# Moving vector work, position patches and K/V fetches inside an attention and expert layer on eight cores

## The chip, the cores and the metric

The kernel runs on all eight cores of one Trainium2 chip, four cores to a die. Each core runs the same program on its own half of one sequence. The metric is the device time of the slowest core, in microseconds. The engines are named as in the profile: PE (TensorE, matrix multiplications), ACT (ScalarE), DVE (VectorE), POOL (GpSimd, here little more than a queue that issues DMAs) and SP (SyncE, the other queue that issues DMAs). Each engine runs its own instruction list in order, and the engines meet at semaphores.

## The reference

Input x is 4 x 4096 x 1024. One layer is computed, with layer norms in front of both parts:

```python
qkv = (x @ Wqkv.T + bqkv)                       # x layer-normed; 16 heads of 64
content = einsum('bhik,bhjk->bhij', q, k) / sqrt(64)
rp  = einsum('bhik,rk->bhir', q, Wr) + br       # 257 relative positions
pos = take_along_axis(rp, clip(j - i, -128, 128) + 128)
out = softmax(content + pos) @ v                # added to x
# mixture of experts on layernorm(x): 2 shared and 16 routed, top 4
shared = sum gelu(x @ up_s.T) @ down_s.T
gate = top-4 of softmax(x @ router_w.T)
routed = sum (gelu(x @ up_r.T) * gate) @ down_r.T
x = x + shared + routed
```

## The kernel before

A core owns 2048 queries and needs the keys and values of all 4096 positions of its sequence. It projects q, k and v for them, writes them to HBM, and then runs attention in 32 groups. Group g covers 512 queries (block g % 4) of one pair of heads (chunk ch = g // 4), in 32 steps of 128 keys. A step is a score product for both heads (`tensor_qk`), an exponential of 128 x 1024 on ACT, and a value product into the PSUM banks OA and OB (`tensor_pv`), which runs three steps behind. The score banks SP0 to SP2 are handed round; before PE writes a bank again, its last reader must have finished (`tensor_bank`).

Far keys get their position logit from two extra contraction rows, the e rows. Near keys (the band, 6 steps of each group: 12, 13, 14, 20, 22 and 30, in group 0 the last six) need one value per diagonal. For these, PE computes the position logits of group g + 1 during group g, at steps 14, 17, 21 and 24 (`tensor_rp`; group 1 at steps 12, 15, 18 and 21 of group 0). DVE copies them out of the score banks (`vector_rp`, eight rows; the drain on L769 signals each), SP writes them to HBM and reads them back skewed (`sync_pos`: L281, L285), and PE adds them in with identity products. For the first and the last query block of a head pair (g % 4 is 0 or 3) one 128 x 128 piece has to be corrected, because the core's half of the sequence ends there: `vector_patch` (L788, L791, the drain on L794) waits for the positions to land and rewrites the piece in place. PE waits for it at the first band step of a group with g % 4 = 0 and at the last band step of a group with g % 4 = 3.

After a group, `vector_out` copies OA and OB out (L881, L883), and `vector_finish` normalises: step 0 and step 1 are one reciprocal each on 64 x 512 (L860, L862), step 2 is two products, step 3 adds to x_own. `vector_bias_rows` turns the far-key logits of one block of 512 queries into e rows in four operations; SP stores them (`sync_e_store`).

In what order things happen is written out by hand. SP issues, for group g + 1, the q rows (L259), the e rows (L273), in every fourth group one 1 MB piece of x_own (L294), and then the positions; it begins when PE has finished the scores of group g - 1, and the position write waits for the eight evictions. The two stores of e rows 2 and 3 stand in SP's list after the first piece of x_own and ahead of the position write of group 1. POOL fetches K and V of head pair ch (four DMAs, L384 and L390) into one of two buffers, when the value products that used the buffer are done; the fetch is first read in group 4 ch.

The experts run over two halves of the core's tokens (th = 0, 1). Expert e has eight up-projections, each followed by a GELU on ACT and, for routed experts (e from 2), a gate product on DVE (`vector_act`, L992). The 16 down-projections of expert e - 1 come after the up-projections of expert e; DVE adds each to x_own (`vector_down`, L1001) and so frees one of four PSUM banks. The activations stand in four buffers between ACT and DVE. The finishes of the last two attention groups, 30 and 31, are placed inside this stage.

Of the kernel before, what the change touches and what calls it, by code (L numbers as in the profile page):

```python
# [15 lines left out]
NKC, NQT, NE, ED = 32, 16, 18, 512  # L16
NG = 32
# [50 lines left out]
def up_at(th, e, i):  # L68

    if e < 2:  # L70
        return th * 144 + i // 4 * 8 + e * 4 + i % 4
    return th * 144 + e * 8 + i
# [27 lines left out]
def build_program():  # L100
# [115 lines left out]
    def sems(names):  # L216
        return [es.enter_context(nc.semaphore(n)) for n in names.split()]
# [19 lines left out]
    t_qk, s_exp, t_pv, t_oa, v_oa, v_ob, v_epf = sems("t_qk s_exp t_pv t_oa v_oa v_ob v_epf")  # L237
# [157 lines left out]
    def gpsimd_program(E):  # L395
        E.dma_start(out=wraug[0:64, :], in_=wrpadT.ap()).then_inc(d_w, 16)
        E.dma_start(out=wedge[:, :].rearrange("p (f c) -> p f c", f=8),
                    in_=wedge_i.ap()).then_inc(d_w, 16)
        E.dma_start(out=wrt_sb[:, :].rearrange("p (c r) -> p c r", c=8),
                    in_=bass.AP(wrtT, 0, [[16, 128], [128 * 16, 8], [1, 16]])).then_inc(d_wrt, 16)  # L400
        for dst, src, sem in ((wk, wkT, d_wk), (wq, wqT, d_wq), (wv, wvT, d_wv)):
            for c in range(8):
                E.dma_start(out=dst[:, c * 1024:(c + 1) * 1024],
                            in_=src.ap()[c * 128:(c + 1) * 128, :]).then_inc(sem, 16)

        E.memset(big1[64:68, 16384:24576], 1.0)
        E.drain()
        E.memset(vaug[0].rearrange("p (k c) -> p k c", c=192)[:, :, 64:128], 1.0)
        E.drain().then_inc(p_ones, 1)
        E.wait_ge(d_vst[0], 16 * 8)  # L410
        E.wait_ge(d_vst[1], 16 * 8)
        gpsimd_v_load(E, 0, 0, 16, d_va[0])
        E.wait_ge(t_v, 48)
        E.memset(big1[64:66, 0:8192], 1.0)
        E.drain().then_inc(p_ones, 1)
        E.wait_ge(v_xln, 8)
        E.memset(big1[64:66, 8192:16384], 1.0)
        E.drain().then_inc(p_ones, 1)
        E.wait_ge(d_vst[0], 16 * 14)
        E.wait_ge(d_vst[1], 16 * 14)  # L420
        gpsimd_v_load(E, 0, 16, 28, d_va[1])

        E.wait_ge(d_kst[0], 16 * 23)
        gpsimd_k_load(E, 0)
        E.wait_ge(d_vst[0], 16 * 16)
        E.wait_ge(d_vst[1], 16 * 16)
        gpsimd_v_load(E, 0, 28, 32, d_va[2])
        for i in range(4):
            E.wait_ge(d_kst[i], 16 * 24)
        E.wait_ge(d_e, 64)  # L430
        E.memset(vaug[1].rearrange("p (k c) -> p k c", c=192)[:, :, 64:128], 1.0)
        E.drain().then_inc(p_ones, 1)
        for ch in range(1, 8):
            E.wait_ge(t_pv, max(4 * (ch - 1), 1) * NKC)
            gpsimd_k_load(E, ch)
            gpsimd_v_load(E, ch, 0, 32, d_v[ch % 2])
        for th in range(2):
            for e in range(NE):
                n = th * NE + e

                if n == 0:
                    E.wait_ge(t_pv, 28 * NKC)
                elif n == 1:
                    E.wait_ge(d_rpw, 16 * NG)
                    E.wait_ge(v_patch, 16)
                else:
                    E.wait_ge(t_u, up_at((n - 2) // NE, (n - 2) % NE, 7) + 1)
                E.dma_start(out=wup[e % 2].rearrange("p (c q) -> p c q", c=8),
                            in_=bass.AP(wupT, e * D * ED, [[ED, 128], [128 * ED, 8], [1, ED]])
                            ).then_inc(d_wu[e % 2], 16)  # L450
                if n == 0:
                    E.wait_ge(t_qk, 31 * NKC)
                elif n == 1:
                    E.wait_ge(t_pv, NG * NKC)
                else:
                    E.wait_ge(t_d, down_at((n - 2) // NE, (n - 2) % NE, 15) + 1)
                E.dma_start(out=wdn[e % 2].rearrange("p (c q) -> p c q", c=4),
                            in_=bass.AP(wdnT, e * D * ED, [[D, 128], [128 * D, 4], [1, D]])
                            ).then_inc(d_wd[e % 2], 16)
# [311 lines left out]
    def vector_edges(E, g):  # L771

        if g % 4 in (0, 3):
            j, ecol = (0, 384) if g % 4 == 0 else (3, 128)
            E.drain()
            for hh in range(2):
                E.tensor_copy(scal[:, 24 + hh:25 + hh],
                              rpsb[:, (hh * 4 + j) * 512 + ecol:(hh * 4 + j) * 512 + ecol + 1])
            E.drain()

    def vector_patch(E, g):

        if g % 4 in (0, 3):
            j, p, col = (0, 0, 0) if g % 4 == 0 else (3, 2, 1)
            E.wait_ge(d_pos[g % 2], 16 * (g // 2 + 1))
            for hh in range(2):
                at = (hh * 4 + j) * 384 + p * 128
                E.tensor_scalar(ptmp, pos[g % 2][:, at:at + 128], scal[:, 24 + hh:25 + hh],  # L788
                                nbr[:, col:col + 1], ALU.subtract, ALU.mult)
                E.drain()  # L790
                E.tensor_scalar(pos[g % 2][:, at:at + 128], ptmp, scal[:, 24 + hh:25 + hh],  # L791
                                None, ALU.add)
                E.drain()
            E.drain().then_inc(v_patch, 1)  # L794
# [41 lines left out]
    def vector_bias_rows(E, blk, steps=range(4)):  # L836

        lo, hi = blk * 512, (blk + 1) * 512
        ET = f32c[0:64, lo:hi]
        for k in steps:  # L840
            if k == 0:
                E.tensor_scalar(ET, sqn[:, lo:hi], scal[0:64, 18:19], scal[0:64, 5:6],
                                ALU.mult, ALU.add)
                E.drain()
            elif k == 1:
                E.tensor_sub(ET, edg[:, lo:hi], ET)
                E.drain()
            elif k == 2:
                E.tensor_copy(ebf[:, lo:hi], ET)
                E.drain()  # L850
            else:
                E.tensor_sub(ebf[:, 2048 + lo:2048 + hi], ET, ebf[:, lo:hi])
                E.drain().then_inc(v_e, 1)
# [149 lines left out]
    def vector_program(E):  # L1003
# [29 lines left out]
        for s_i in range(8):  # L1033
            n_g = pr_base[s_i + 1] - pr_base[s_i]
            for u in range(n_g + 8):
# [14 lines left out]
                if u < n_g:  # L1050
                    g = pr_base[s_i] + u
# [20 lines left out]
        vector_bias_rows(E, 1)  # L1072
        vector_rp(E, 0)
        vector_edges(E, 0)
        vector_bias_rows(E, 2)
        vector_bias_rows(E, 3)
        for g in range(NG - 2):
            vector_rp(E, g + 1)
            if g == 0:
                vector_patch(E, 0)  # L1080
            vector_edges(E, g + 1)
            vector_out(E, g)
            vector_finish(E, g, [0, 1])
            vector_patch(E, g + 1)
            vector_finish(E, g, [2, 3])
        vector_rp(E, NG - 1)
        vector_edges(E, NG - 1)
        E.wait_ge(t_qk, 28 * NKC)
# [13 lines left out]
        for th in range(2):  # L1102
            if th:
                for i in range(16):
                    vector_down(E, 0, NE - 1, i)
            for e in range(2):
                for i in range(8):
                    vector_down(E, th, e, i)
            if th == 0:
                for k in range(7):  # L1110
                    vector_route(E, 0, k)
            for i in range(8, 16):
                vector_down(E, th, 0, i)
            if th == 0:
                vector_gateT(E, 0)
            for i in range(8, 16):
                vector_down(E, th, 1, i)
            for e in range(2, NE):
                for i in range(8):
                    vector_act(E, th, e, i)  # L1120
                    if th == 0 and e == 3 and i % 2:
                        vector_finish(E, NG - 2, [i // 2])
                    if th == 0 and i % 2:
                        if e in (6, 7, 8):
                            vector_ln2(E, 2, (e - 6) * 4 + i // 2)
                        if e in (10, 11, 12):
                            vector_ln2(E, 3, (e - 10) * 4 + i // 2)
                        if e in (14, 15) and (e - 14) * 4 + i // 2 < 7:
                            vector_route(E, 1, (e - 14) * 4 + i // 2)
                if th == 0 and e == NE - 1:  # L1130
                    vector_gateT(E, 1)
                if th == 0 and e == 2:
                    vector_finish(E, NG - 1)
                if e > 2:
                    for i in range(16):
                        vector_down(E, th, e - 1, i)
# [214 lines left out]
```

## Time and profile before

| | |
|---|---|
| median of 3 runs | 2484.74 us (2484.36 to 2485.48) |
| the profiled execution | 2486.89 us, span of its slowest core (core 4) 2485.4 us |
| PE busy | 2362.0 us, 95% of the span |
| DVE busy | 1444.5 us, 58% |
| ACT busy | 1318.0 us, 53% |
| POOL busy | 136.7 us, 5% |

The profile is one execution, and the rows below are of its slowest core. Shares are averages over the projections (to about 400 us), attention (to about 1450 us) and the experts. In a timeline row the number in brackets is the idle time of the engine ahead of the instruction, and behind the arrow stands what ended it. An L number is a line of the kernel; all matrix multiplications go through one helper on L463, so they are told apart by the tiles they write and read (SP, OA, OB are PSUM banks; `big` holds q, k, position and weight tiles, `f32s` values and weights, `edgt` the copied OA and OB). The clock PEclk is what was granted to PE: 1.00 is 2.4 GHz, 0.50 is 1.2 GHz.

### The profile page before, as it was taken

The numbers are of one execution on the slowest core, as the hardware profiler recorded it, in microseconds if no ns is written. First come the engines' busy times: TensorE is split into PE (matmuls) and PEld (weight loads), VectorE is DVE, ScalarE is ACT, GpSimd is POOL, SyncE is SP. The second block draws the span as 40 slices with busy tenths as digits, with TensorE's granted clock in tenths as the row PEclk, the third lists the DMA queues.
The fourth block names the chain that finished last, engine by engine and source line by source line (L and its number), as shares of the span: only waits on it lengthen the run. The fifth ranks groups of instructions, "written<-read, shape, count | busy, mean of one in ns | idle before, by whom it ended". The sixth has DMA issues, their size and how long they took to land.

```text
span 2485.4 us, 38083 instructions; the slowest of 8 cores (2460.7 to 2485.4 us)
## 1 busy us (share of the span) xinstructions
PE 2362.0 (95%) x11860; PEld 1096.6 (44%) x11860; DVE 1444.5 (58%) x2411; ACT 1318.0 (53%) x1604; POOL 136.7 (5%) x144
## 2 busy tenths in 40 slices
PE   1999998999899999999999998999999999999999
PEld 0444443544444444444444443444444444444444
DVE  3565574555545554555555687576766645556556
ACT  1443434999899998999999941222221111111110
POOL 3000020000000000000000000000000000000000
PEclk8999998999999998999999999999999999999999
DMA  9332414543433423343433326444554574555563
GB/s 179 126 106 97 139 64 121 129 111 95 111 95 90 107 80 82 94 108 95 111 95 94 87 34 102 77 77 79 92 93 77 85 143 71 99 84 80 82 99 92
DMA packets 188386, 241.25 MB, mean 97 GB/s; under 512 B 9666, under 2 KB 141826, under 8 KB 186148
## 3 DMA queue, kind: packets, MB, share of 16 engines
q0 software_dynamic: 64816, 98.94, 23.8%
q1 hardware_dynamic: 123380, 139.87, 20.2%
q8 instruction: 108, 1.77, 0.3%
q14 instruction: 82, 0.67, 0.1%
HBM read 257.42 MB, written 63.50 MB: 129 GB/s over the span
## 4 chain that ended last, share of the span: by engine, by line
PE 78%; DVE 7%; DVEq 6%; DMA 5%; issue 2%; ACT 2%; SPq 1%; ACTq 0%; POOL 0%; POOLq 0%
PE SP L463 54%; PE OA L463 12%; PE OB L463 12%; DVEq L863 2%; DVE edgt L860 2%; DMA big<-e_hbm 1%; DVEq L884 1%; DMA f32s<-wupT 1%; DVE big L992 1%; DMA rp_hbm<-f32s 1%; DMA big<-q_hbm 1%; DMA f32c<-brpad 1%; DVE f32s L765 0%; ACT f32c L1190 0%; DMA k_hbm<-bfc 0%
## 5 line engine op out<-in xcount | busy, mean ns | idle before, releaser
L1234 ACT ACTIVATE bfc<-SP 128x1024 bf16<-128x1024 f32 x1024 | 964.8, 1048 | 88.8 <-PE SP L463 79.2
L463 PE MATMUL SP<-big 66*128 66x512 bf16 (+4 forms) x3008 | 788.7, 356 | 35.1 <-DVEq L794 12.6
L463 PE MATMUL SP<-big,f32s 128*128 128x512 bf16 x2880 | 640.5, 380 | 12.9 <-DVE x_own L1001 5.6
L1190 ACT ACTIVATE f32c<-SP 128x512 f32<-128x512 f32 x256 | 152.5, 597 | 680.9 <-PE SP L463 656.2
L463 PEld LDWEIGHTS SP<-big,f32s 128*128 128x128 bf16 x2880 | 280.9, 98 | 357.1 <-issue 22.4
L463 PEld LDWEIGHTS SP<-big 66*128 66x128 bf16 (+1 forms) x3008 | 274.4, 98 | 370.0 <-issue 148.8
L463 PE MATMUL OB<-bfc,f32s 128*128 128x512 bf16 x1024 | 392.2, 383 | 6.6 <-DVE edgt L883 6.6
L463 PE MATMUL OA<-bfc,f32s 128*128 128x512 bf16 x1024 | 394.0, 385 | 0.3 <-DVE edgt L881 0.2
L992 DVE TENSOR_TENSOR big<-f32c,bfc 128x512 bf16<-128x512 f32 x256 | 175.8, 691 | 252.9 <-ACT f32c L1190 249.5
L765 DVE CAST f32s<-SP 128x257 bf16<-128x257 f32 x256 | 110.0, 430 | 225.0 <-PE SP L463 198.0
L1001 DVE TENSOR_TENSOR x_own<-x_own,SP 128x512 f32<-128x512 f32 x288 | 194.2, 686 | 71.8 <-PE SP L463 70.1
L463 PE MATMUL SP<-big,x_own 128*128 128x512 bf16 x768 | 179.3, 381 | 17.2 <-DVEq L829 17.2
L881 DVE COPY edgt<-OA 128x512 f32<-128x512 f32 x31 | 21.4, 692 | 221.3 <-PE OA L463 221.3
L463 PEld LDWEIGHTS OB<-bfc,f32s 128*128 128x128 bf16 x1024 | 101.2, 99 | 103.5 <-issue 19.1
L463 PEld LDWEIGHTS OA<-bfc,f32s 128*128 128x128 bf16 x1024 | 99.4, 97 | 97.8 <-issue 14.9
L463 PEld LDWEIGHTS SP<-big,x_own 128*128 128x128 bf16 x768 | 75.4, 98 | 109.0 <-issue 19.4
L463 PE MATMUL SP<-x_own,big 128*128 128x512 bf16 x512 | 119.9, 379 | 1.5 <-DVE f32s L1064 1.3
L1001 DVE TENSOR_TENSOR x_own<-x_own,OB 128x512 f32<-128x512 f32 x144 | 99.0, 687 | 23.5 <-PE OB L463 23.5
L1001 DVE TENSOR_TENSOR x_own<-x_own,OA 128x512 f32<-128x512 f32 x144 | 99.0, 687 | 22.9 <-PE OA L463 22.8
L463 PE MATMUL SP<-iden_bf,big 128*128 128x128 bf16 x768 | 107.1, 221 | 0.0
L860 DVE RECIPROCAL edgt<-edgt 64x512 f32<-64x512 f32 x31 | 103.8, 3348 | 3.2 <-issue 0.4
L862 DVE RECIPROCAL edgt<-edgt 64x512 f32<-64x512 f32 x31 | 103.7, 3347 | 0.4
(151 smaller groups left out, 1726.0 us busy)
## 6 DMA issues: line engine op xcount, KB each, us to landing
f32s<-wupT POOLq DMA_DIRECT2D x36, 1024.0 KB, 12.8
rp_hbm<-f32s SPq DMA_DIRECT2D x32, 1024.0 KB, 4.6
big<-rp_hbm SPq DMA_DIRECT2D x32, 768.0 KB, 5.3
big<-wdnT POOLq DMA_DIRECT2D x18, 1024.0 KB, 8.2
f32s<-wdnT POOLq DMA_DIRECT2D x18, 1024.0 KB, 8.3
big<-q_hbm SPq DMA_DIRECT2D x64, 256.0 KB, 6.2
x_own<-xT SPq DMA_DIRECT2D x4, 2048.0 KB, 11.2
big<-xT SPq DMA_DIRECT2D x4, 2048.0 KB, 11.0
```

What stands on the lines that cost most here:

```text
L463: return E.matmul(dst, lhsT, rhs, start=start, stop=stop, skip_group_check=True)
L765: E.tensor_copy(rpsb[:, r * 512 + 128:r * 512 + 385], lg)
L860: E.reciprocal(rec[0:64, :], o[0][64:128, :])
L862: E.reciprocal(rec[64:128, :], o[1][0:64, :])
L863: E.drain()
L881: E.tensor_copy(o[0], OA[:, :]).then_inc(v_oa, 1)
L884: E.drain()
L992: E.tensor_mul(act[e % 2][:, ec * 1024 + jp * 512:ec * 1024 + (jp + 1) * 512], gel[(r_i * 8 + i) % 4], gbc[r_i % 2][:, jp * 512:(jp + 1) * ...
L1001: E.tensor_add(x_own[:, at:at + 512], x_own[:, at:at + 512], DN[d % 4]).then_inc(v_d, 1)
L1190: E.activation(dst, UP[u % 2], AF.Gelu).then_inc(s_u, 1)
L1234: E.activation(pch[c % 4], SP[qk_bank[c][0]][:, :], AF.Exp).then_inc(s_exp, 1)
```

## The change

Five places are edited; no operation is added or removed.

- The patch of group g + 1 moves from behind both reciprocals of group g's finish to between them.
- Bias rows 2 and 3 move from ahead of the evictions of group 1's position logits to behind them and behind the patch of group 0.
- The K and V fetch of head pair 1 waits for the end of group 1 instead of group 0; those of pairs 2 to 7 wait for six more value products, that is six steps into the group instead of at its start.
- The finish of group 30, inside expert 3, follows activations 1, 4, 6 and 7 instead of 1, 3, 5 and 7.
- The finish of group 31 goes from behind expert 2 into expert 4, in the same four places.

```diff
         for ch in range(1, 8):
-            E.wait_ge(t_pv, max(4 * (ch - 1), 1) * NKC)
+
+            E.wait_ge(t_pv, 2 * NKC if ch == 1 else 4 * (ch - 1) * NKC + 6)
             gpsimd_k_load(E, ch)
             gpsimd_v_load(E, ch, 0, 32, d_v[ch % 2])
...
         vector_rp(E, 0)
         vector_edges(E, 0)
-        vector_bias_rows(E, 2)
-        vector_bias_rows(E, 3)
         for g in range(NG - 2):
             vector_rp(E, g + 1)
             if g == 0:
                 vector_patch(E, 0)
+                vector_bias_rows(E, 2)
+                vector_bias_rows(E, 3)
             vector_edges(E, g + 1)
             vector_out(E, g)
-            vector_finish(E, g, [0, 1])
+            vector_finish(E, g, [0])
             vector_patch(E, g + 1)
-            vector_finish(E, g, [2, 3])
+            vector_finish(E, g, [1, 2, 3])
...
                     vector_act(E, th, e, i)
-                    if th == 0 and e == 3 and i % 2:
-                        vector_finish(E, NG - 2, [i // 2])
+                    if th == 0 and e in (3, 4) and i in (1, 4, 6, 7):
+                        vector_finish(E, NG + e - 5, [(1, 4, 6, 7).index(i)])
...
-                if th == 0 and e == 2:
-                    vector_finish(E, NG - 1)
```

## Rows read from the trace of the kernel before

**Rows 1.** The page's first line: span of the slowest core, and of all.

```profile
span 2485.4 us, 38083 instructions; the slowest of 8 cores (2460.7 to 2485.4 us)
```

**Rows 2.** Waits of PE, 399 to 1600 us: total us, times, longest.

```profile
PE SP L463 <- DVEq L794: 12.6, 7, 1.9
PE SP L463 <- DVEq L769: 10.7, 10, 4.8
PE SP L463 <- DMA big<-e_hbm: 6.7, 3, 3.0
...
PE SP L463 <- DVE x_own L1001: 5.9, 2, 4.9
PE SP L463 <- DMA big<-q_hbm: 3.6, 1, 3.6
...
PE SP L463 <- ACT f32c L1190: 2.0, 1, 2.0
```

**Rows 3.** Busy time by stretch (groups 3 and 4): length, engines, clock, DMA.

```profile
508.13:539.75 31.62, 30.59 (x174) 15.02 (x173) 18.09 (x37) 30.02 (x33) 0.00 (x0) 1.00 0.26 73
539.75:573.14 33.39, 30.64 (x174) 14.90 (x173) 17.88 (x35) 30.14 (x33) 4.48 (x4) 1.00 0.60 136
```

**Rows 4.** The same view, two stretches after waits; the 0.50 and 0.51 are PEclk.

```profile
422.50:432.70 10.20, 10.20 (x27) 3.89 (x27) 3.28 (x12) 5.12 (x5) 1.81 (x1) 0.50 0.49 164
...
811.60:815.00 3.40, 3.40 (x18) 1.97 (x16) 1.21 (x4) 2.02 (x3) 0.00 (x0) 0.51 0.76 166
```

**Rows 5.** Timeline of DVE, groups 0 and 4: start, us, operation, [idle before].

```profile
414.95 0.54 DVE L842 TENSOR_SCALAR f32c<-f32c,scal 64x512 f32<-64x512 f32 x1
...
419.48 0.68 DVE L852 TENSOR_TENSOR f32s<-f32c,f32s 64x512 bf16<-64x512 f32 x1
...
541.13 3.35 DVE L860 RECIPROCAL edgt<-edgt 64x512 f32<-64x512 f32 x1
...
549.20 0.29 DVE L791 TENSOR_SCALAR big<-f32c,scal 128x128 bf16<-128x128 f32 x1
```

**Rows 6.** Tile view of rp_hbm, group 1's position read, issued at 441.45.

```profile
DMA to landing us min/median/max: 5.1/5.1/5.1
```

**Rows 7.** Timeline of PE, groups 0 to 4, instructions after a wait or at a band.

```profile
399.62 1.01 PE L463 MATMUL SP<-big 66*128 66x512 bf16 x2 [3.05 <-DMA big<-e_hbm]
...
455.18 0.22 PE L463 MATMUL SP<-big 66*128 66x128 bf16 x1
...
522.44 0.59 PE L463 MATMUL SP<-big 66*128 66x512 bf16 x2 [0.73 <-DVEq L769]
...
549.97 0.22 PE L463 MATMUL SP<-big 66*128 66x128 bf16 x1 [1.91 <-DVEq L794]
...
553.63 0.38 PE L463 MATMUL SP<-wraug,big 68*128 68x257 bf16 x2 [0.62 <-DMA big<-e_hbm]
```

**Rows 8.** The page's DMA issues: count, KB each, median us to landing.

```profile
big<-rp_hbm SPq DMA_DIRECT2D x32, 768.0 KB, 5.3
...
big<-q_hbm SPq DMA_DIRECT2D x64, 256.0 KB, 6.2
```

**Rows 9.** Tile view of rp_hbm, group 4's position read, issued at 537.94.

```profile
DMA to landing us min/median/max: 8.4/8.4/8.4
```

**Rows 10.** Timeline of the issuing queues, start of group 4.

```profile
538.40 1.45 SPq L259 DMA_DIRECT2D big<-q_hbm  x2
...
540.41 1.08 POOL L384 DMA_DIRECT2D big<-k_hbm  x2 [88.20 <-PE OB L463]
```

**Rows 11.** Timelines of PE and DVE, expert 4.

```profile
1560.89 15.70 PE L463 MATMUL SP<-big,f32s 128*128 128x512 bf16 x72
...
1565.35 0.69 DVE L992 TENSOR_TENSOR big<-f32c,bfc 128x512 bf16<-128x512 f32 x1 [1.03 <-ACT f32c L1190]
```

**Rows 12.** Tile view of q_hbm, q rows of group 3, issued 476.3 and 476.9.

```profile
DMA to landing us min/median/max: 8.3/8.7/9.1
```

**Rows 13.** Tile view of q_hbm, q rows of group 9, issued 664.9 and 665.6.

```profile
DMA to landing us min/median/max: 7.8/12.2/16.7
```

## The prediction

> **What bounds the kernel now.** I read the page first. The slowest core spans 2485.4 us [rows 1], and TensorE is busy for 95% of that, so time can only come from its idle gaps and from stretches in which its clock is halved. Next come the waits of TensorE from the start of attention to early in the feed-forward stage [rows 2]: 12.6 us in seven waits for the drain of the logit patch, 10.7 us in ten for the eviction of the position logits (one of them 4.8), 10.3 us for the DMAs that bring q and e rows, 7.9 us in the feed-forward stage for VectorE and the activations behind it. Third, stretches cut at the OA copies (L881), one per attention group [rows 3]. A quiet group takes 31.6 us with TensorE busy for 30.6; group 4 takes 33.4. ScalarE is busy for 30.0 and 30.1 of them, so a quiet group can fall by at most about 1.5 us before the exponentials bound it. Fourth, the granted clock after the gaps [rows 4]. It falls to 0.5, which is 1.2 of 2.4 GHz, in three stretches of 10.2 us that follow the 4.8 us wait and two of the row waits, and in five of 3.4 us: three at patch waits, two at the feed-forward waits. TensorE is busy all through them, so half of each is lost: 5.1 or 1.7 us.
>
> Times below are for core 4, in us after that group's OA copy where they carry a plus.
>
> **A. Bias rows 2 and 3.** In the first group VectorE runs eight bias-row operations from 414.95 to 420.16, ahead of the first evictions of the next group's position logits [rows 5]. TensorE needs a bank back and stands 4.8 us, then runs 10.2 us at half clock. The edit puts these 5.2 us after all eight evictions and the patch of group 0; the next thing there is the group's OA copy. Gain: 4.8 less some 0.2 (the eviction itself) plus 5.1, so 9.7. What is late next is SP's queue: the two e stores wait for the bias rows and stand ahead of the position write and read of group 1. Those leave some 1.8 us sooner than now (9.9 sooner for the evictions, 8.1 later for patch, bias rows and store issues), while TensorE comes 9.9 sooner. Today's slack is from 441.45 + 5.1 [rows 6] to 455.18 [rows 7], 8.6 us, which leaves about 0.5. I charge 0.5 (bounds 0 and 3): **9.2**. At worst, with the clock still falling, A gives 1.6.
>
> **B. The patch between the reciprocals.** In group 4 the reciprocals run from +1.38 to +8.1 and the last patch operation ends at +9.74 [rows 5]. TensorE resumes at 549.97 after 1.9 [rows 7], so it was ready for the first band step at +8.3. One reciprocal (3.35) less ahead of it ends the patch at +6.4: all seven waits go. The same operations still stand ahead of the next evictions (both reciprocals, patch, two products, the sum), so that chain ends no earlier. In the groups whose patch does not hold TensorE it then waits 0.73 at 522.44 for those evictions [rows 7]. Once the patch wait is gone, its seven groups must meet the same 0.73. Idle gained: 12.6 - 7 x 0.73 = 7.5. The three 3.4 us stretches at these waits go too, as the group with the 0.73 wait holds clock 1.00 [rows 3]: 5.1. **12.6** together (bounds 0, if the eviction wait takes over all of it, and 17.7). The condition is that the positions have landed when the first reciprocal ends, +4.73. Their read is issued at 537.94, -1.8, and lands in 5.3 at the median [rows 8], +3.5; it took 8.4 beside the K/V load [rows 9], +6.6.
>
> **C. K/V loads six steps into the group (ch 2 to 7).** Today the four DMAs leave POOL at 540.41, +0.7 [rows 10]. In group 4 TensorE waits 0.62 more at 553.63 for e rows [rows 7]. Of the 10.3 us in [rows 2], 3.05 is the entry wait at 399.62 [rows 7] and stays; 7.2 us falls in groups 4, 8 and 16, with two 10.2 us stretches of half clock. Six steps at four 0.216 us matmuls (72 take 15.7 [rows 11], 15.5 without the last one's overlap) move the load by 5.2 to +5.9. By then the q rows, issued from -1.4 [rows 10] with a median of 6.2 [rows 8], are landing. TensorE is ready for them at 553.63 - 0.62 - 1.91 = 551.10, +11.35. POOL has nothing else queued before the expert weights, and the data is first read four groups later, so the later issue delays nobody. Both the waits and the stretches should go: 7.2 + 10.2 = **17.4** (bounds 0 and 17.4). Should the load come so late that it meets the next position write, B's condition suffers one group on.
>
> **D. The last two finishes in the feed-forward stage.** The finish of group 31 now runs whole (two reciprocals, three more operations) after expert 2, then that of group 30 inside expert 3. It costs 2.0 + 4.9 idle [rows 2] and two stretches of 3.4, together 10.3. After the change each expert, 3 and 4, carries one finish after activations 1, 4, 6 and 7. I lay expert 4's operations out from the rows: activation 1 ends at 1566.04 and one follows every 1.73 [rows 11]; with 3.35 after 1 and again after 4, 1.4 after 6 and 0.9 after 7 the first down-projection sum ends at 1579.65. TensorE ends its eight up-projections at 1560.89 + 8 x 1.727 = 1574.7 and needs the fourth bank back after four 0.864 us projections, 1578.15: a wait of 1.65 with the semaphore, in each of the two experts. Of the seven patch waits of 1.8, three brought a 3.4 us stretch, so I add 2 x 3/7 x 1.7 = 1.5. ScalarE's casts after expert 5 wait for all 32 finishes; the last now comes within expert 4, still ahead of them. Gain 10.3 - 3.3 - 1.5 = **5.5** (bounds: -3.2 with a 10.2 us stretch after each, 10.3 with no wait).
>
> **E. K/V load of ch 1 moved to the end of group 1.** There it meets what C takes it away from: the q and e rows of group 3, issued just ahead of it, and the 1 MB x_own fetch that SP issues in every fourth group. Beside the fetch alone the q rows took 8.3 and 9.1 us instead of 6.2 [rows 12]; beside a K/V load alone up to 16.7 [rows 13]. No group has both, so the cost is bounded: 0, since most groups with a load lost nothing, to 5.5 (group 8, 3.6 + 1.9) + 2.8 (the fetch) + 5.1 (clock) = 13.4. The nearest rows are groups 4 and 8, where rows arrived 2.5 and 5.5 us after TensorE would have been ready: 4.0 on average, 2.6 of clock on average (none and 5.1), and half of the 2.8 for the fetch: a **loss of 8**.
>
> **The sum.** 9.2 + 12.6 + 17.4 + 5.5 - 8 = 36.7; 2485.4 - 36.7 = 2448.7 in the span. The profiled execution took 2486.9, 1.5 outside the span, so 2450.2; the median shown is 2.1 below that execution, so **2448**. The sum is the slowest core's; the others span down to 2460.7 [rows 1] and run the same edits, so I take none to overtake it.
>
> **Rivals.** (1) *The load of ch 1 hides.* Equal turns, or the luck of the later groups: E is 0, 2440. For it: most loaded groups show no row wait. Against: groups 4 and 8, and the extra fetch. (2) *The eviction wait takes the patch wait's place in full.* B gives nothing: 2460.7. For it: VectorE's chain is as long as before. Against: 0.73, not 1.8, in the groups that have it today. (3) *The clock falls elsewhere.* Idle time goes but half-clock stretches stay as long as before: 5.1 + 5.1 + 10.2 + 1.9 lost, 2470. For it: a wait of 1.8 sometimes brings a fall and sometimes none. Against: no 0.73 wait did. (4) *Positions late at the patch: slower.* It decides at +4.73. If the K/V load still overlaps the read and it lands at +6.6 [rows 9], VectorE stands 1.9 with a reciprocal and the evictions behind it; the eviction wait grows to 2.6 in seven groups. That is 18.2 + 5.1 idle instead of 17.7, and seven stretches of 3.4 instead of three, 6.8; C gives nothing, A and D stay, E costs 8: 5.6 + 6.8 - 9.2 - 5.5 + 8 = 5.7 longer, 2490.
>
> **How the numbers follow.** Forecast 0.56 (own range 2441 to 2457), (1) 0.20, (2) 0.12, (3) 0.08, (4) 0.04. The range 2437 to 2464 leaves out (4), most of (3) and the edge of (1). Within 0.2% is 2479.8 to 2489.7, about what a measurement tells from no change; only halves of (4) reach it or pass it. Faster 0.95, same 0.02, slower 0.03.
>
> **What would show it.** Right: no 4.8 us wait and clock 1.00 in the first group; no TensorE wait for the patch drain, but about fourteen eviction waits of 0.73; group 4 at 31.5 instead of 33.4, and so with the other groups that have a load; two waits near 1.65 at the down-projections of experts 2 and 3; a new row wait in group 2. Wrong: VectorE idle before the patch (rival 4), eviction waits above 1 us (2), half clock without a wait ahead (3), no wait in group 2 (1). The forecast fails as a whole if TensorE's gaps go and the span stays, for then something else bounds the group.

## The result and the profile after

The changed kernel takes 0.9917 of the time before, 95% interval [0.9894, 0.9939]: about 20.6 us less, where 36.7 were forecast. By that ratio it stands at 2464 us, not 2448. One of the eight runs of each kernel is left out of this, because one die ran at a lower clock in it; the medians of the other seven are 2461.8 and 2484.7 us. So the direction was right and the size was not. The page's first line of the changed kernel, answering [rows 1]:

```profile
span 2461.5 us, 38083 instructions; the slowest of 8 cores (2433.7 to 2461.5 us)
```

Core 4 is again the slowest, but the cores now lie 28 us apart. Span and mean granted clock of three of them:

```profile
core 2: 2433.7 us, clock 0.994
...
core 4: 2461.5 us, clock 0.988
...
core 7: 2435.4 us, clock 0.993
```

The waits of TensorE on core 4, from 399 to 1600 us, answering [rows 2]. Lines below L431 have moved down by one, so L770 is the old L769 (the eviction), and L1002 the old L1001:

```profile
PE SP L464 <- DVEq L770: 18.4, 17, 4.3
PE SP L464 <- DMA big<-e_hbm: 8.0, 2, 4.2
...
PE SP L464 <- DVE x_own L1002: 4.3, 3, 1.6
```

The row for the patch (12.6 us, seven times) is gone. The evictions have grown from 10.7 to 18.4 us and still hold one wait of 4.3. The row waits fell to two: the entry and a new one in group 2. TensorE's timeline shows that new one and the others that the prediction had named, answering [rows 7]: the one in the first group, the one in group 2, and two at down-projections.

```profile
422.41 0.65 PE L464 MATMUL SP<-big 66*128 66x512 bf16 x2 [4.26 <-DVEq L770]
...
489.16 0.59 PE L464 MATMUL SP<-wraug,big 68*128 68x257 bf16 x2 [3.77 <-DMA big<-e_hbm]
...
1525.58 1.89 PE L464 MATMUL SP<-big 128*128 128x512 bf16 x8 [1.59 <-DVE x_own L1002]
...
1554.95 1.89 PE L464 MATMUL SP<-big,f32s 128*128 128x512 bf16 x8 [1.59 <-DVE x_own L1002]
```

Busy time by stretch for groups 2, 3, 4, 7, 8 and 9 of core 4, in the columns of [rows 3] (length, PE, PEld, DVE, ACT, POOL, PEclk, DMA share, GB/s):

```profile
474.20:511.20 37.00, 33.01 (x174) 15.80 (x173) 16.82 (x33) 30.16 (x33) 4.51 (x4) 0.91 0.62 150
511.20:543.50 32.30, 30.59 (x174) 15.02 (x173) 18.08 (x37) 30.02 (x33) 0.00 (x0) 1.00 0.29 76
543.50:575.20 31.70, 30.47 (x174) 15.04 (x173) 17.91 (x36) 30.09 (x34) 4.49 (x4) 1.00 0.62 140
636.30:671.90 35.60, 33.68 (x174) 16.16 (x173) 18.05 (x37) 30.10 (x33) 0.00 (x0) 0.90 0.27 71
671.90:709.50 37.60, 33.94 (x174) 16.20 (x173) 18.94 (x36) 30.42 (x34) 4.57 (x4) 0.91 0.53 122
709.50:740.00 30.50, 30.28 (x174) 14.89 (x173) 16.57 (x31) 29.89 (x33) 0.00 (x0) 1.00 0.29 82
```

Group 4 is close to what the forecast said, 31.7 instead of 33.4. Groups 2, 7 and 8 are not quiet: they are 4 to 7 us longer than a quiet group and their clock is at 0.90 or 0.91. Group 2 is step E. In groups 7 and 8 VectorE stands ahead of the patch. VectorE's timeline of group 8, answering the rows of group 4 in [rows 5]; L861 and L863 are the reciprocals, L789 and L792 the patch:

```profile
673.29 3.35 DVE L861 RECIPROCAL edgt<-edgt 64x512 f32<-64x512 f32 x1
678.35 0.40 DVE L789 TENSOR_SCALAR f32c<-big,scal,nbr_sb 128x128 f32<-128x128 bf16 x1 [1.71 <-DMA big<-rp_hbm]
...
679.83 1.26 DVE L792 TENSOR_SCALAR big<-f32c,scal 128x128 bf16<-128x128 f32 x1
681.25 3.35 DVE L863 RECIPROCAL edgt<-edgt 64x512 f32<-64x512 f32 x1 [0.17 <-issue]
```

The positions landed at +6.3 instead of the +4.73 that step B had named as its condition. VectorE's stand is then handed on: the second reciprocal and the evictions come later, and TensorE waits for them.

```profile
689.08 1.01 PE L464 MATMUL SP<-big 66*128 66x512 bf16 x2 [2.24 <-DVEq L770]
```

The same happened, with stands of 0.8, 0.4 and 1.06 us, in groups 3, 4 and 7 of this core, where the eviction waits are 1.4, 1.0 and 1.7 us; core 6 has one stand of 0.8 us, the other cores none over 0.31. On core 4 it costs about 11 us (groups 3, 7 and 8 are 0.8, 4.2 and 6 us longer than the 31.5 of the groups that are like them and quiet).

From core 4's stretches, before less after: entry into attention -0.7, first group 4.1, group 2 -6.5, the other groups 19.2, the last OA copy to the end 7.7; together 23.8, by which its span fell.

### The profile page after: what moved, and what is told of

Its sections match the earlier page's. It is cut to its first block, busy times and chain, and to the rows that moved or that the text cites. A ratio compares the mean times of both kernels' runs of the same rounds, so it can differ in the third digit from the quotient of the medians.

```text
span 2461.5 us, 38083 instructions; the slowest of 8 cores (2433.7 to 2461.5 us)
## 1 busy us (share of the span) xinstructions
PE 2349.6 (95%) x11860; PEld 1093.2 (44%) x11860; DVE 1444.9 (59%) x2411; ACT 1317.0 (54%) x1604; POOL 137.0 (6%) x144
## 4 chain that ended last, share of the span: by engine, by line
PE 77%; DVE 9%; DVEq 5%; DMA 5%; issue 2%; ACT 2%; SPq 0%; ACTq 0%
PE SP L464 54%; PE OA L464 12%; PE OB L464 12%; DVE edgt L863 2%; DMA big<-rp_hbm 2%; DMA rp_hbm<-f32s 1%; DVEq L885 1%; DVE f32s L766 1%; DVEq L791 1%; DVE big L993 1%; DMA big<-e_hbm 1%; DMA f32c<-brpad 1%; DVEq L770 1%; DVE edgt L861 1%; DVEq L868 0%
## 5 line engine op out<-in xcount | busy, mean ns | idle before, releaser
L464 PE MATMUL SP<-big 66*128 66x512 bf16 (+4 forms) x3008 | 782.5, 354 | 29.2 <-DVEq L770 18.4
L1002 DVE TENSOR_TENSOR x_own<-x_own,SP 128x512 f32<-128x512 f32 x288 | 194.1, 686 | 69.9 <-PE SP L464 67.9
L464 PEld LDWEIGHTS OB<-bfc,f32s 128*128 128x128 bf16 x1024 | 100.7, 98 | 102.4 <-issue 17.5
L1002 DVE TENSOR_TENSOR x_own<-x_own,OB 128x512 f32<-128x512 f32 x144 | 99.0, 688 | 23.3 <-PE OB L464 23.3
L1002 DVE TENSOR_TENSOR x_own<-x_own,OA 128x512 f32<-128x512 f32 x144 | 99.0, 687 | 22.0 <-PE OA L464 21.9
L861 DVE RECIPROCAL edgt<-edgt 64x512 f32<-64x512 f32 x31 | 103.8, 3348 | 3.2 <-issue 0.4
L863 DVE RECIPROCAL edgt<-edgt 64x512 f32<-64x512 f32 x31 | 103.7, 3346 | 2.6 <-issue 2.3
## 6 DMA issues: line engine op xcount, KB each, us to landing
x_own<-xT SPq DMA_DIRECT2D x4, 2048.0 KB, 12.6
```

Source lines behind the costliest of these rows:

```text
L464: return E.matmul(dst, lhsT, rhs, start=start, stop=stop, skip_group_check=True)
L861: E.reciprocal(rec[0:64, :], o[0][64:128, :])
L863: E.reciprocal(rec[64:128, :], o[1][0:64, :])
L1002: E.tensor_add(x_own[:, at:at + 512], x_own[:, at:at + 512], DN[d % 4]).then_inc(v_d, 1)
```

## The experiments

All ratios are to the kernel before, with the 95% interval; the changed kernel's own is 0.9917 [0.9894, 0.9939]. 0.001 is 2.5 us.

**e1: the bias rows back.**

```diff
+        vector_bias_rows(E, 2)
+        vector_bias_rows(E, 3)
         for g in range(NG - 2):
...
-                vector_bias_rows(E, 2)
-                vector_bias_rows(E, 3)
```

> The changed kernel with bias rows 2 and 3 back in their old place; all else stays changed. Theory W (the 4.2 us wait that is left in group 0 is the position write: the evictions of group 1's logits overwrite the buffer that the write of group 0 reads, so the old bias rows lay in a hole that was there anyway): the wait of TensorE in group 0 is 4.8 us instead of 4.2, and the time is 0 to 4 us above the changed kernel (the half-clock stretch behind the wait may be longer). Rival B (my prediction: the bias rows themselves were the wait): the time is about 9 us above the changed kernel.

Measured: 0.9922 [0.9896, 0.9948], no difference. The wait in the first group is 4.8 us on every core, against 3.5 to 4.3 in the changed kernel, and the group takes 44.4 to 47.7 us against 41.6 to 43.3. On average over the cores the bias rows were worth 3 us of that stretch, not 9.

**e2: a second buffer for group 1's logits.** What VectorE waits for in the changed kernel's first group stands in its timeline:

```profile
415.16 0.21 DVE L778 CAST scal<-f32s 128x1 f32<-128x1 bf16 x2 [0.17 <-issue]
420.41 0.43 DVE L766 CAST f32s<-SP 128x257 bf16<-128x257 f32 x1 [5.04 <-DMA rp_hbm<-f32s]
```

The evictions of group 1 write into the one buffer out of which SP is still writing group 0's logits to memory. That write was issued at 415.09 and landed at 420.3. The experiment gives group 1 a buffer of its own:

```diff
+    rpsb1 = X_B[:, 28672:32768]
...
-            if r == 0 and g:
+            if r == 0 and g > 1:
```

> The changed kernel with a second buffer for the position logits of group 1, so that their eviction need not wait for the position write of group 0. Theory W: VectorE's 5.0 us of idle time in group 0 for that DMA goes, TensorE's wait of 4.2 us falls below 1 us, and the first group is 4 to 6 us shorter on every core. Rival B, or a wait that only moves (the patch of group 0 waits for positions that land as late as before): the first group is shorter by less than 2 us.

Measured: 0.9863 [0.9838, 0.9889]. The first group takes 36.5 to 37.6 us on all cores, 5 to 6 less, and the longest eviction wait of core 4 falls from 4.3 to 1.3:

```profile
PE SP L466 <- DVEq L773: 10.5, 15, 1.3
```

So this write was the wait, and the bias rows had lain almost wholly in its shadow.

**e3 and e4: the fetch of block 1 back at the end of group 0, and six steps into group 2.**

```diff
-            E.wait_ge(t_pv, 2 * NKC if ch == 1 else 4 * (ch - 1) * NKC + 6)
+            E.wait_ge(t_pv, NKC if ch == 1 else 4 * (ch - 1) * NKC + 6)
```

```diff
-            E.wait_ge(t_pv, 2 * NKC if ch == 1 else 4 * (ch - 1) * NKC + 6)
+            E.wait_ge(t_pv, 2 * NKC + 6 if ch == 1 else 4 * (ch - 1) * NKC + 6)
```

> The changed kernel with the K/V fetch of head pair 1 back at the end of group 0. Theory E (that fetch beside the x_own fetch delays the q and e rows of group 3): group 2 takes 30.6 us on all cores instead of 37 on five of them, no row wait in it, 6 us less on the slowest core; in group 1 up to 3 us may come back, as its rows and positions are issued later than before the change. Rival X (the x_own fetch alone does it; one core had a 1.5 us wait there in the kernel before): row waits of 1.5 to 4 us stay in group 2.

> The changed kernel with the K/V fetch of head pair 1 six steps into group 2, as the other pairs have it. Theory E: group 2 takes 30.6 us on all cores and group 1 stays as it is, 6 us less on the slowest core. Rival X: row waits of 1.5 to 4 us stay in group 2, since the x_own fetch is still there.

Measured: e3 0.9929 [0.9906, 0.9951], e4 0.9885 [0.9844, 0.9926]. In both the row wait of group 2 is gone on every core, so step E's cause is shown, and the x_own fetch alone (rival X) is not it. In e3 group 1 pays for it, against the expectation: 39.7 to 46 us on all eight cores, with waits of 6 to 13 us, on seven of them for the positions of group 1. In the kernel before, with the fetch in the same place and the bias rows early, group 1 took 30.5 us. With the bias rows behind the evictions, the e stores and the position write come later on SP and meet the fetch: the new place of the bias rows is what makes this move necessary. e4 pays nothing in group 2, though its gain of 8 us lies within the intervals.

**e5: the patch back behind both reciprocals.**

```diff
-            vector_finish(E, g, [0])
+            vector_finish(E, g, [0, 1])
             vector_patch(E, g + 1)
-            vector_finish(E, g, [1, 2, 3])
+            vector_finish(E, g, [2, 3])
```

> The changed kernel with the logit patch behind both reciprocals again; all else stays. Theory (as step B of the prediction): TensorE's waits for the patch drain come back in seven groups at 1.8 to 1.9 us each in place of 0.65 us eviction waits there, so groups 4, 12, 16 and so on go from 31.5 to 32.7 or, with a 3.4 us stretch at half clock, to 34.4; on a core with no other trouble the span grows by 7 x 1.2 = 8 us, up to 13 with three such stretches (2434 to 2442..2447). On the slowest core, where the changed kernel lost about 11 us on positions that came late for the early patch, the later patch hides up to 3.3 us of lateness in each group, so the 11 us come back as a gain: slowest-core ratio to the kernel before 0.990 to 0.997. Rival: the eviction wait had taken the patch wait's place in full, then the groups stay at 31.5 and the quiet cores at 2434.

Measured: 1.0052 [1.003, 1.0075], slower than the kernel before, and 33 us slower than the changed one. Both theories missed: in the six groups with a fetch the patch waits are 3.2 to 3.3 us and not 1.8, with 3.4 or, mostly, 6.8 us at half clock behind each, and these groups take 35.5 to 37 us. Two of the four patch operations take about 0.9 and 1.25 us in place of 0.35, in those groups alone, on every core. e11 and e13 follow this up.

**e6: the last two finishes back.**

```diff
-                    if th == 0 and e in (3, 4) and i in (1, 4, 6, 7):
-                        vector_finish(E, NG + e - 5, [(1, 4, 6, 7).index(i)])
+                    if th == 0 and e == 3 and i % 2:
+                        vector_finish(E, NG - 2, [i // 2])
...
+                if th == 0 and e == 2:
+                    vector_finish(E, NG - 1)
```

> The changed kernel with the last two finishes back where they were (the one of group 31 whole after expert 2, the one of group 30 inside expert 3). Theory (step D): the stretch from the last attention group's OA copy to the end goes from 1030.6 back to 1038 us on each core, that is 7 to 8 us longer (two waits of 2.0 and 4.9 us in place of two of 1.6, and two stretches of 3.4 us at half clock back); nothing moves in attention. Ratio to the kernel before about 0.9947. Rival: the gain of that stretch came from the earlier end of attention (weights loaded earlier, another phase of the code loads), then it stays at 1031.

Measured: 0.9933 [0.9916, 0.9951]. From the last OA copy to the end it takes 1036.4 to 1042.6 us, mean 1038.4, against 1028.3 to 1031.8, mean 1030.1: 8.4 us, where the theory said 7 to 8. In the time, 4 us of it show, within the intervals.

**e7: products and sum of each finish behind the next evictions.**

```diff
             vector_rp(E, g + 1)
+            if g:
+                vector_finish(E, g - 1, [2, 3])
...
-            vector_finish(E, g, [1, 2, 3])
+            vector_finish(E, g, [1])
...
+        vector_finish(E, NG - 3, [2, 3])
```

> The changed kernel with the two products and the sum of each finish taken off VectorE's chain ahead of the next evictions and put behind them (2.1 us less ahead of the evictions). Theory: the 14 waits of 0.65 to 1.0 us for the evictions of the position logits are the end of that chain and go (9 to 10 us per core), groups 4, 11, 12 and so on fall from 31.5 to 30.6, and late positions at the patch cost up to 2 us less each: every core's span falls by 9 to 10 us, the slowest by 10 to 18; ratio to the kernel before 0.985 to 0.988. Rival: ScalarE, busy for 30.0 us of a group, or the postponed operations ahead of the OA copy take over, and groups stay at 31.3 to 31.5: no gain.

Measured: 0.9867 [0.9841, 0.9893]; the fourteen eviction waits are gone, so they were the end of VectorE's chain. The best core falls by 8 us to 2425.7. Row waits in groups 1, 2 and 16, 12.8 us in all on the slowest core of the profiled execution, take part of it back.

**e8: the three edits of e2, e4 and e7 together.**

> The changed kernel with three edits together: the second buffer for the logits of group 1 (no wait for the position write in group 0), the K/V fetch of channel block 1 six steps into group 2 as the others, and the products behind the evictions. Theory: the parts add up, since each takes away a wait of its own: group 0 at 36.5 (5 to 6 us less), no row wait in group 2 (0 or 6 to 11), no eviction waits (9 to 10): quiet cores at 2420, the slowest at 2424 to 2435; ratio to the kernel before 0.976 to 0.981. Rival: late positions at the patch, which come from fetches that meet each other, stay on the slowest core with 10 us or more: ratio 0.983 or above.

Measured: 0.9795 [0.978, 0.9809]: faster than both kernels. The waits of core 4, from 399 to 1400 us, next to the changed kernel's:

```profile
PE SP L466 <- DMA big<-rp_hbm: 2.6, 1, 2.6
...
PE SP L466 <- DVEq L773: 0.6, 3, 0.2
```

Attention with its first group is 14 to 28 us shorter than in the changed kernel on each core; but the stretch from the last OA copy to the end grew by 2 to 7 us (to 1032 to 1038), with a wait of up to 4 us for expert weights on some cores. Part of what attention gains is given back there.

**e9: the fetches of blocks 2 to 7 back at the start of their groups.**

```diff
-            E.wait_ge(t_pv, 2 * NKC if ch == 1 else 4 * (ch - 1) * NKC + 6)
+            E.wait_ge(t_pv, 2 * NKC if ch == 1 else 4 * (ch - 1) * NKC)
```

> The changed kernel with the K/V fetches of channel blocks 2 to 7 issued at the start of their groups again (block 1 stays). Theory (step C, and rival 4): the load meets the rows and the positions of the next group. On several cores waits for q and e rows come back in groups 4, 8, 16, and with the patch now early, VectorE also stands ahead of the patch for positions that land at +6 instead of +4; slowest core 10 to 25 us longer than with the fetch six steps later, ratio to the kernel before 0.995 to 1.002. Rival: the row waits before came from how far a core lags, not from where in the group the fetch stands; then nothing changes, ratio 0.990 to 0.993.

Measured: 0.9909 [0.988, 0.9938], the same as the changed kernel: the theory missed. Row waits come back in group 16 of cores 1, 4, 5 and 6 (1.7 to 5.0 us). Groups 4 and 8 have none on any core; of the other groups with a fetch only group 24 of core 7 has one, of 0.9 us. VectorE stands for late positions on core 7 (1.1 and 1.9 us) and core 1 (0.6 and 0.4). The slowest core spans 2457.9 against 2461.5. With the other edits in place, step C is worth nothing that can be measured: 2 us less without it, where the two intervals leave some 9 us either way.

**e10: fetches cut to a sliver.** The kernel leaves out the rest of K and V of blocks 2 to 7.

```diff
-            E.dma_start(out=kaug[ch % 2][hh][0:64, :],
+            n = 64 if ch > 1 else S
+            E.dma_start(out=kaug[ch % 2][hh][0:64, 0:n],
...
-            gpsimd_v_load(E, ch, 0, 32, d_v[ch % 2])
+            gpsimd_v_load(E, ch, 0, 1 if ch > 1 else 32, d_v[ch % 2])
```

> The changed kernel with the fetches of K and V for channel blocks 2 to 7 cut to a sliver (64 of K's columns, one of V's 32 blocks, the same instructions and semaphores; attention then runs on stale K and V). Theory N: a core's position reads run late (6 to 8.6 us in place of 5) when they meet the fetches of other cores that are some us ahead, since its own fetch leaves only at +6.3, when the read should have landed. Then with slivers the reads of the groups with a fetch (4, 8, 16, 20, 24) take 4.7 to 5.5 us on every core, VectorE's stands ahead of the patch over 0.5 us go, no group after the second is over 32 us, and the slowest core falls to about 2450: ratio to the kernel before 0.985 to 0.989. The fetch of block 1 is whole, so group 2 keeps its row wait. Rival: reads are late by what the core itself queues ahead of them (x_own, position write, q rows); then they stay at 7 to 8.6 us on one or more cores.

Measured: 0.9891 [0.9869, 0.9913]. The position reads of core 4 after group 2, first in the changed kernel:

```profile
DMA to landing us min/median/max: 4.4/5.0/8.6
```

and with the slivers:

```profile
DMA to landing us min/median/max: 4.4/4.7/7.4
```

No core has a stand of VectorE ahead of the patch over 0.3 us, and no group from 3 to 30 is over 32 us. In each of the ten other kernels with the early patch and whole fetches at least one core stands for over 0.3 us (up to 3.0, in e1). So the stands go with the K/V fetches. It isn't the delay in group 2 that brings them: cores 2, 4 and 6 of e10 have it too (group 2 takes 39 to 41.1 us), and their reads of groups 3 to 8 take 4.5 to 5.9 us. In the changed kernel it can't be the core's own fetch: in group 8 the read was due by +4.73, and that fetch left at +6.3. That leaves the fetches of other cores. It fits that in e4 the reads of group 8 take 7.5 to 8.1 us on four cores, those that had fallen behind, and 4.7 to 5.1 on the other four. But this is by elimination: the traces of two cores have no common zero that would show the overlap, and in the changed kernel core 4's reads take 6.5 to 8.6 us in all of groups 2 to 8, also where no fetch is due. That stays open. Nor is it the change that made these reads long: those of groups 2, 4 and 8 on core 4 took 8.2, 8.4 and 8.7 us before [rows 9] and take 7.9, 7.2 and 8.6 after. The tile view of the last, issued at 669.7:

```profile
DMA to landing us min/median/max: 8.6/8.6/8.6
```

Before, the late patch hid them. The ratio is just outside what was expected, because group 0 and group 2 still cost the slow cores 5 to 10 us each.

**e11: e5 with the fetches twelve steps into the group.**

```diff
-            E.wait_ge(t_pv, 2 * NKC if ch == 1 else 4 * (ch - 1) * NKC + 6)
+            E.wait_ge(t_pv, 2 * NKC if ch == 1 else 4 * (ch - 1) * NKC + 12)
```

> The kernel of the late patch (patch behind both reciprocals) with the K/V fetches of blocks 2 to 7 twelve steps into the group instead of six, so that GpSimd's issuing of the four DMAs (4.5 us) falls behind the patch and not on it. Theory: it was the issuing on GpSimd that stretched two of the four patch operations from 0.35 to 0.9 and 1.25 us and so made the patch waits 3.2 instead of 1.75; now all are 0.35 again, the seven waits 1.7 to 1.9, the groups with a fetch 32.7 to 34.4 instead of 36.7: seven groups of 2.3 to 4 us, 16 to 28 us less than with six steps; ratio to the kernel before 0.994 to 0.999. Rival: the patch is slow for a reason on VectorE or in the order alone (the late patch itself); then the waits stay at 3.2 and the ratio at 1.005.

Measured: all patch operations take 0.35 us again on every core, and the waits of core 4 from 450 to 1400 us read as in [rows 2]:

```profile
PE SP L464 <- DVEq L795: 12.6, 7, 1.9
```

Only two runs could be compared, 2474.5 and 2478.4 against 2482.8 to 2489.5 before, so there is no interval; the spans are 2446.4 to 2476.9 against 2474.3 to 2487.6 in e5. So the place of the fetch relative to the patch decides the length of the patch operations, not the patch's own place.

**e12 and e13: steps B and C alone, on the kernel before.** The first edit is that of the change, the second its fetch without the move of block 1.

```diff
-            vector_finish(E, g, [0, 1])
+            vector_finish(E, g, [0])
             vector_patch(E, g + 1)
-            vector_finish(E, g, [2, 3])
+            vector_finish(E, g, [1, 2, 3])
```

```diff
-            E.wait_ge(t_pv, max(4 * (ch - 1), 1) * NKC)
+            E.wait_ge(t_pv, NKC if ch == 1 else 4 * (ch - 1) * NKC + 6)
```

> The kernel before with step B alone: the patch between the two reciprocals, K/V fetches, bias rows and finishes as before. By step B of the prediction, 12.6 us go (7.5 idle, 5.1 clock): the seven patch waits of 1.8 are replaced by eviction waits of 0.66, row waits stay; ratio to the kernel before 0.994 to 0.996. If the patch is what brings most of what I shared out between B and C (the kernel changed but for C ran as fast as the changed one), the row waits and their stretches at half clock shrink too, and the ratio is 0.988 to 0.992. Rival (late positions): the fetch at the start of the group delays the positions and VectorE stands ahead of the patch in the groups with a fetch: ratio 0.997 or above.

> The kernel before with step C alone: K/V fetches of blocks 2 to 7 six steps into their groups, the patch behind both reciprocals. Theory (GpSimd's issuing stretches the patch operations that it falls on): two patch operations take 0.9 and 1.25 us in place of 0.35 in the six groups with a fetch, the patch waits are 3.2, the groups 35.6 to 37 in place of 32.5 to 34.1 without a row wait; 15 to 22 us more, of which the row waits that go give back 7 to 17 on the slowest core: ratio to the kernel before 1.000 to 1.008. Step C as predicted: 17.4 us less, 0.993.

Measured: B alone 0.9952 [0.9937, 0.9966], 12 us less; C alone 1.0037 [1.0022, 1.0052], 9 us more. In e12 the row waits stay (up to 6.9 us, in group 16), and VectorE stands for late positions on cores 0, 2, 5 and 6, for up to 1.8 us. In e13 no core has a row wait in a group with a fetch, as step C had said, yet the patch waits of core 4 (450 to 1400 us) are

```profile
PE SP L463 <- DVEq L794: 21.2, 7, 3.3
```

and group 12 shows why. VectorE's timeline (start, length), then GpSimd's, then TensorE's:

```profile
796.09 3.35 DVE L862 RECIPROCAL edgt<-edgt 64x512 f32<-64x512 f32 x1
799.59 0.88 DVE L788 TENSOR_SCALAR f32c<-big,scal,nbr_sb 128x128 f32<-128x128 bf16 x1
800.54 0.29 DVE L791 TENSOR_SCALAR big<-f32c,scal 128x128 bf16<-128x128 f32 x1
800.91 1.25 DVE L788 TENSOR_SCALAR f32c<-big,scal,nbr_sb 128x128 f32<-128x128 bf16 x1
802.24 0.29 DVE L791 TENSOR_SCALAR big<-f32c,scal 128x128 bf16<-128x128 f32 x1
```

```profile
797.62 1.08 POOL L384 DMA_DIRECT2D big<-k_hbm  x2 [125.32 <-PE OB L463]
798.70 3.44 POOL L390 DMA_DIRECT2D f32s<-v_hbm  x2
```

```profile
802.86 0.26 PE L463 MATMUL SP<-big 66*128 66x128 bf16 x1 [3.20 <-DVEq L794]
```

GpSimd issues its four DMAs from 797.62 to 802.14. Of the three patch operations that begin in that time two take 0.88 and 1.25 us; the one between them keeps its 0.29.

A rival is that the transfers slow VectorE, not the issuing. The kernel before settles it. There GpSimd issues from +0.7 to +5.1 and the patch begins at +8.2, while the same transfers still run. VectorE's timeline of group 4 of core 4 before, and the busy time of that stretch in the columns of [rows 3]:

```profile
547.99 0.35 DVE L788 TENSOR_SCALAR f32c<-big,scal,nbr_sb 128x128 f32<-128x128 bf16 x1
```

```profile
547.50:549.50 2.00, 0.56 (x3) 0.07 (x1) 1.61 (x5) 1.63 (x2) 0.00 (x0) 1.00 0.98 209
```

The DMA engines are busy for 0.98 of it, and the operation takes 0.35 us.

## Why the prediction was wrong, point by point

**C failed.** The step was "Both the waits and the stretches should go: 7.2 + 10.2 = 17.4", with "the later issue delays nobody" beside it. The row waits do go: neither e13 nor the changed kernel has one in groups 4, 8 and 16 on any core. Two things were wrong in the price.

First, the later issue delays VectorE. GpSimd's issuing moved onto the patch, where it stood before on the reciprocals, which keep their 3.35 us; the prediction had only asked what GpSimd has queued behind it. Alone, the edit costs 9 us (e13). In the change the early patch of B hides this: it is over at +6.2, in group 8 at +6.5, and the issuing begins at +6.27.

Second, the row waits were taken as C's to remove, but with the other edits in place most of them are gone without it. In e9 the slowest core has 1.8 us of them in groups 4, 8 and 16, where core 4 had 7.2 before, and by the timed runs C on top of the rest is worth nothing. The row waits of e9 are those of one profiled execution; why they go is open; B alone does not do it, since they stay in e12.

**A failed as well, by 5.** "Gain: 4.8 less some 0.2" took the bias rows for the cause because they stood ahead of the evictions in [rows 5]. Behind them stood a second wait that ends at almost the same time: in the kernel before, the position write that frees the logit buffer was issued at 414.58 and took 4.9 us, so it landed at 419.5, and the bias rows ended at 420.16. Taking them away could bring 0.6 us of idle time and no more; the wait fell from 4.8 to 4.3 (e2 takes the second wait away too). What A gained, 4.1 us on core 4, is mostly clock, which falls to half for 3.4 us instead of 10.2:

```profile
422.40:425.80 3.40, 3.39 (x10) 1.38 (x11) 1.64 (x6) 1.48 (x2) 0.00 (x0) 0.56 1.10 397
```

**B was right in its price, and its condition failed on the slowest core.** 12.6 forecast, 12 measured alone (e12). All seven patch waits went. On the cores with timely positions fourteen eviction waits of 0.59 to 1.02 us stand where 0.73 had been read. Beside C it is worth more, 33 us (e5), because the early patch is done when GpSimd begins to issue. The condition, positions by +4.73, held on six cores to within 0.31 us. On core 4 it failed in four groups and cost 11 us, and in group 8 the last patch operation slipped past +6.3 and took 1.26 us. The prediction expected C to meet the condition, by taking the core's own fetch away from the read; the long reads on core 4 stayed as long (e10).

**D was low by 2**: two waits of 1.59 us came where 1.65 was worked out, but no half-clock stretch followed either, for which 1.5 had been charged; 7.7 on core 4, 8.4 on average (e6).

**E was nearly right**: a loss of 8 forecast, 6.5 on core 4. On five of the eight cores group 2 takes 6.5 to 11 us longer than a quiet one, and on three it loses nothing. (Its 2.8 for the x_own fetch is 2.1 to 2.9 by [rows 12], which moves the sum by less than 0.4.) The rule of equal turns took the q rows for what decides. On core 4 those of group 3 landed at +7.5 and +10.8, the second near the +10.3 of equal turns between the queues. That agrees with the Trainium skill, DMA: Bandwidth & Descriptors, Queues, rings and completion order, better than the prediction thought. What TensorE waited for, until +15, were the e rows, 8 KB each and issued behind the q rows, which the prediction had not laid out.

On core 4 of the two profiled executions the terms come to A 4.1 (9.2 forecast), B and C together 19.2 (30.0; it would be 30.2 without the 11 that the late positions took), D 7.7 (5.5), E -6.5 (-8) and a later entry -0.7: 23.8 in place of 36.7. So there the shortfall is A and B's condition. That B and C seem to pay in full is not C's merit by e9: the row waits of that execution would mostly have gone without it. By the stretches and the runs of single edits, A 4, B 12, C 0, D 8 and E -6.5 make 17.5, against 20.6 [15, 26] measured; C and A together were put some 22 too high.

Of the rivals, (1) fell on the five cores on which E cost what it did, and held on three. (2) fell: without late positions no eviction wait of those groups is over 1.02 us, and the longer ones of cores 4 and 6 (up to 2.24) stand behind them. (3) fell: half-clock time of core 4 in attention fell from 41.0 to 23.9 us, each stretch at a wait. (4) was named with the right mechanism and too small a chance, and its sign, VectorE idle before the patch, came: it struck the slowest core in four groups with up to 1.7 us, enough to take 11 us, not to make the kernel slower.

## What to carry to other kernels

When an operation ahead of a stalled one is moved away, list every semaphore that the stalled one waits for and when each was last set: the second wait may end 0.6 us before the first. A price that is read from one core's waits holds only while the other edits leave those waits in place. When an instruction that issues DMAs on GpSimd is moved, look at what VectorE runs in the microseconds in which it issues, not only at what the transfer meets. On eight cores, a stage's price is the slowest core's: an edit that trades a sure small wait for a chance of a late transfer is not shown in any one core's profile, and needs its own timed run.

## What was not expected of the hardware

Issuing on GpSimd (4.5 us for four DMAs) stretched the patch's 128x128 TENSOR_SCALAR from 0.35 to about 0.9 and 1.25 us in all six groups with a fetch, on all cores (e5, e13), and not at all when it was moved six steps on (e11) or when only the transfers ran (the kernel before). In e9, where the issuing ends about 0.4 us after the patch begins, one operation in each such group takes 0.45 to 0.48 us. The reciprocals and products beside it keep their length (3.35 and 0.69 us). The Trainium skill, SBUF — State Buffer, SBUF: two separate sides, says that VectorE, in some of its operations, and GpSimd take a pair of ports under an exclusive lock, and that the one that starts later waits; its warning tells of a VectorE operation that keeps GpSimd from writing descriptors. The lengths here (0.35 to 1.25 us) agree with such a lock, with VectorE as the one that waits; that it is this lock, no run here shows.

Which core loses goes with when it enters attention. In the changed kernel cores 1, 2, 5 and 7 enter at 394.4 to 395.8 us and span 2433.7 to 2447.2; cores 0, 3, 4 and 6 enter at 398.7 to 400.3 and span 2450.1 to 2461.5. Four us at the entry become up to 28 at the end. That the late ones meet the fetches of the early ones would explain it; no run here tests that by itself.
